# Attention scores issued in two halves over two steps, the bias of v on VectorE, two blocks projected back between the pairs

## The chip, the cores and the metric

One core of a Trainium2 chip. TensorE (PE) multiplies, VectorE (DVE), ScalarE (ACT) and GpSimd (POOL) work on its results, SyncE (SP) issues transfers; each takes its instructions in order and waits on semaphores. The metric is the device time of one execution in microseconds (us).

## The reference, cut to what matters

The program is a layer made of two halves around a sequence model. Each half (f1, f2) first runs attention with a sink on x of 4 batches x 512 rows x 128 columns: 16 query heads and 4 key and value heads of 64, a rotation of q and k, a window of 128 back, scores without the future.

```
h = _rmsnorm(x, attn_norm_w)
qkv = h @ qkv_w + qkv_b
q = _apply_rope(q, sin, cos); k = _apply_rope(k, sin, cos)
logits = q k^T / sqrt(DH), masked where (j > i) | (i - j > WINDOW)
denom_log = logaddexp(logsumexp(logits), attn_sink)
y = exp(logits - denom_log) @ v
y = y @ proj_w + proj_b
```

It is followed by a gated mixture of 32 experts; between the halves stand a window attention with a linear attention and an MLP. The change touches the attention with a sink alone.

## The kernel before

`sink_attention` (from line 340) is called once for each half. A batch has 4 blocks of 128 rows. Its work comes in two stages, written in order by hand for each engine.

`products` on TensorE makes ten chunks of q and k (two for k first, `ORDER`), each two matmuls of 512 columns, one with the weights and one with the rotated weights (lines 696 and 697). VectorE multiplies them by cosine and sine with the bias (448, 450); the sum of the two is made on VectorE for the chunks of `VECTOR_SUMS` (458) and on GpSimd for the others (564). ScalarE rounds the sum to float16 (610), and GpSimd subtracts to get the low part (556). After chunks 3 and 5 TensorE makes v of two blocks: a matmul of one row spreads the bias (715), and two more add h times the weights (719). ScalarE rounds v (602), VectorE makes its low part from the bank and the rounded part (463).

`pairs` has 32 steps, 8 for each block; a step is a pair of heads with the same key head. Block 0 has 128 keys, the others 256. TensorE scores four heads at a time, `score(m)`, which writes two banks that two steps read (a mask matmul with 742, three products of high and low parts with 747). VectorE takes the row maximum (483), ScalarE the exponentials (627), TensorE turns them (763), ScalarE rounds (642), VectorE subtracts for the low part (490), TensorE mixes with v (780, `mix`), and every second step VectorE takes the result out of its bank (499, `take`). After a block `scales` works out the denominators (516 to 519), and GpSimd scales the heads into y (572).

In TensorE's loop of the pairs the order of a step n is:

```
if n < NP and n % 2 and n // 2 + 2 < NM:
    pe.wait_ge(probed, b * NP + n + 1)
    score(n // 2 + 2)
if n < NP:
    turn(n)
if n >= 1:
    mix(n - 1)
```

In VectorE's it is the row maximum of step n + 1, the take if n is odd, the subtraction of step n - 1; in ScalarE's the exponentials of step n, the rounding of step n - 1.

The projection of a batch lies in the products of the next: after the chunks that `TURNS` names TensorE turns half a block of y (683, `turn_y`) into bank `av`, ScalarE copies it to yT (595, `copy_y`), and after those of `PROJECTS` TensorE projects a block (689). At the end VectorE adds the whole batch to u (439, `add_proj`). For the last batch the same work stands alone behind the pairs (here called the epilogue). A loop over batches runs `pairs(b)` and then `products(b + 1, b)` three times, with the first products ahead of it and the last pairs and the epilogue behind it.

Of the kernel before, what the change touches and what calls it, by code (L numbers as in the profile page):

```python
# [15 lines left out]
ALU = mybir.AluOpType  # L16
# [3 lines left out]
P = 128  # L20
# [319 lines left out]
def sink_attention(nc, g, S, tag, beside):  # L340
# [6 lines left out]
    with ExitStack() as ctx:  # L347
# [13 lines left out]
        one_row = sb("one_row", [1, P])  # L361
# [29 lines left out]
        v_made, ones = S(tag + "_v_made"), S(tag + "_ones")  # L391
# [10 lines left out]
        NM = NP // 2  # L402

# [3 lines left out]
        VALUES_MADE, VALUES_LOW = (3, 5), (5, 7)  # L407
        VECTOR_SUMS = (0, 1, 7, 9)
        TURNS = {1: (0,), 2: (1,), 3: (2,), 4: (3,), 5: (4,), 6: (5,), 7: (6,), 8: (7,)}
        PROJECTS = {3: 0, 5: 1, 7: 2, 9: 3}  # L410
# [6 lines left out]
        with nc.Block() as block:  # L417
            @block.vector
            def _(dve):
# [3 lines left out]
                dve.memset(one_row[:, :], 1.0).then_inc(ones, 1)  # L423
# [10 lines left out]
                def add_proj(b, first):  # L434
                    if first:
                        dve.wait_ge(u_made, 3)
                    dve.wait_ge(projected, b * BPS + BPS)
                    at = g.u[:, bass.DynSlice(b * BPS, BPS), :]
                    dve.tensor_tensor(at, misc[:, :].rearrange("p (i d) -> p i d", d=D), at, ALU.add).then_inc(added, 1)

                def rope(b, tail):

                    for k, ch in enumerate(ORDER):
# [15 lines left out]
                        if k in VALUES_LOW:  # L459
                            h = VALUES_LOW.index(k)  # L460
                            dve.wait_ge(v_rounded, b * 2 + h + 1)
                            at = (slice(None), slice(2 * h, 2 * h + 2), slice(None), slice(0, DH))
                            dve.tensor_tensor(v_low[at], v_banks[h][:, :].rearrange("p (j h e) -> p j h e", j=2, e=DH), v_high[at],
                                              ALU.subtract).then_inc(v_parted, 1)
                    if tail is not None:
                        add_proj(tail, True)

                def pairs(b, last):
# [7 lines left out]
                    def row_max(n):  # L476
# [3 lines left out]
                        dve.wait_ge(scored, b * NM + n // 2 + 1)  # L480
# [41 lines left out]
                    for n in range(NP + 2):  # L522
# [8 lines left out]
                        if n > PAIRS and n % PAIRS == 1:  # L531
                            scales(n // PAIRS - 1)
                        if n == NEXT_NORM and not last:
# [9 lines left out]
                add_proj(NB - 1, False)  # L543
# [40 lines left out]
            def _(act):  # L584
# [5 lines left out]
                def copy_y(b, j):  # L590
# [4 lines left out]
                    act.activation(yT[:, 4 * (j % 2):4 * (j % 2) + 4, :], av[:, :].rearrange("p (j q) -> p j q", q=P),  # L595
                                   ACT.Copy).then_inc(yT_ready, 1)

                def round_values(b, h, tail):
                    act.wait_ge(v_made, b * 2 + h + 1)
                    if tail is not None:  # L600
                        act.wait_ge(mixed, b * NP)
                    act.activation(v_high[:, 2 * h:2 * h + 2, :, 0:DH], v_banks[h][:, :].rearrange("p (j h e) -> p j h e", j=2, e=DH),
# [1588 lines left out]
```

## Time and profile before

| what | value |
|---|---|
| median of 3 runs | 1840.33 us (1839.35 to 1841.98) |
| profiled execution, its own time | 1839.82 us |
| its span, first to last instruction | 1838.0 us |
| mean granted clock of TensorE | 0.868 of full speed |
| busy: TensorE, VectorE, ScalarE, GpSimd | 1242.5, 1158.0, 824.6, 695.7 us |

Busy times are sums over the span; the stages have different limits, so they are read stage by stage. Of the span, the attention with a sink takes the stretches from about 30 to 439 us and from about 1124 to 1534 us.

### The profile page before, as it was taken

The numbers are of one execution on the slowest core, as the hardware profiler recorded it, in microseconds if no ns is written. First come the engines' busy times: TensorE is split into PE (matmuls) and PEld (weight loads), VectorE is DVE, ScalarE is ACT, GpSimd is POOL, SyncE is SP. The second block draws the span as 40 slices with busy tenths as digits, with TensorE's granted clock in tenths as the row PEclk, the third lists the DMA queues.
The fourth block names the chain that finished last, engine by engine and source line by source line (L and its number), as shares of the span: only waits on it lengthen the run. The fifth ranks groups of instructions, "written<-read, shape, count | busy, mean of one in ns | idle before, by whom it ended". The sixth has DMA issues, their size and how long they took to land. (4 is left out here: it accounts for less than half of the span.)

```text
span 1838.0 us, 34798 instructions
## 1 busy us (share of the span) xinstructions
PE 1242.5 (68%) x10657; PEld 848.7 (46%) x10740; DVE 1158.0 (63%) x2988; ACT 824.6 (45%) x1985; POOL 695.7 (38%) x746
## 2 busy tenths in 40 slices
PE   3787878885278717877777766687888875378700
PEld 1455545555156504646464542455555554266400
DVE  4775848583945437878788745866758573755422
ACT  1554647373244304656565531545546462345300
POOL 1523141410077656363634003422231410177475
PEclk9899999997589957989898977899999996599955
DMA  4400000000034711000000000000000000034712
GB/s 120 151 1 2 1 1 2 1 2 24 0 83 100 75 42 24 13 23 11 23 11 12 1 0 1 1 1 2 1 2 1 1 1 24 11 96 99 71 50 64
DMA packets 59888, 52.91 MB, mean 29 GB/s; under 512 B 13426, under 2 KB 51956, under 8 KB 59764
## 3 DMA queue, kind: packets, MB, share of 16 engines
q0 software_dynamic: 10240, 20.99, 7.2%
q1 hardware_dynamic: 47588, 29.16, 5.4%
q8 instruction: 83, 1.36, 0.3%
q10 hardware_dynamic: 1936, 1.07, 0.2%
q14 instruction: 41, 0.34, 0.1%
HBM read 33.36 MB, written 15.73 MB: 27 GB/s over the span
## 5 line engine op out<-in xcount | busy, mean ns | idle before, releaser
L627 ACT ACTIVATE f_probs<-bank,f_neg_max 128x256 f32<-128x256 f32 (+1 forms) x512 | 200.0, 446 | 45.6 <-DVE f_neg_max L483 38.1
L572 POOL TENSOR_TENSOR f_y<-f_raw,f_scale 128x1024 f32<-128x1024 f32 x32 | 60.9, 1903 | 419.5 <-DVE f_scale L519 419.5
L1094 POOL DMA_INDIRECT f_tile_rows<-rows,f_tile_tokens x192 | 184.1, 959 | 51.6 <-issue 49.7
L490 DVE TENSOR_TENSOR f_p_low<-bank,f_p_high 128x512 f16<-128x512 f32 (+1 forms) x256 | 158.5, 619 | 67.9 <-ACT f_p_high L642 67.3
L642 ACT ACTIVATE f_p_high<-bank 128x512 f16<-128x512 f32 (+1 forms) x256 | 140.1, 547 | 98.3 <-PE bank L763 98.2
L780 PE MATMUL bank<-f_v_low,f_p_high 128*128 128x65 f16 x896 | 109.6, 195 | 80.7 <-DVE f_p_low L490 79.8
L483 DVE TENSOR_REDUCE f_neg_max<-bank 128x2 f32<-128x512 f32 (+1 forms) x256 | 156.5, 615 | 10.1 <-PE bank L747 10.0
L763 PE MATMUL bank<-const,f_probs 128*128 128x128 f32 x896 | 154.0, 289 | 8.5 <-ACT f_probs L627 8.5
L1178 DVE COPY f_tile_actT<-bank 128x128 f32<-128x128 f32 x192 | 56.0, 291 | 138.3 <-PE bank L1142 137.6
L448 DVE SCALAR_TENSOR_TENSOR f_rope_a<-bank,qk_bias,const 128x512 f32<-128x512 f32 x80 | 59.8, 748 | 121.6 <-PE bank L697 121.6
L780 PEld LDWEIGHTS bank<-f_v_low,f_p_high 128*128 128x128 f16 x896 | 82.7, 97 | 113.8 <-DVE f_p_low L490 106.5
L1137 PE MATMUL bank<-w_up,f_tile_rowsT 128*128 x384 | 133.4, 431 | 0.0
L1162 ACT ACTIVATE f_tile_rowsT<-bank,col 128x128 f32<-128x128 f32 x192 | 70.6, 368 | 123.5 <-PE bank L1130 119.7
L1718 ACT ACTIVATE l_probs<-bank,l_neg_max 128x256 f32<-128x256 f32 (+1 forms) x256 | 100.5, 450 | 55.8 <-DVE l_neg_max L1465 54.7
L763 PEld LDWEIGHTS bank<-const,f_probs 128*128 128x128 f32 x896 | 95.0, 143 | 32.3 <-ACT f_probs L627 20.3
L780 PE MATMUL bank<-f_v_high,f_p_low 128*128 128x65 f16 x896 | 108.6, 195 | 0.0
L780 PE MATMUL bank<-f_v_high,f_p_high 128*128 128x65 f16 x896 | 107.6, 193 | 0.0
L1130 PE MATMUL bank<-const,f_tile_rows 128*128 128x128 f32 x192 | 60.8, 317 | 65.0 <-DMA f_tile_rows<-rows,f_tile_tokens 55.6
L610 ACT ACTIVATE f_q_high<-f_rope_a 128x512 f16<-128x512 f32 x64 | 40.3, 630 | 137.3 <-POOL f_rope_a L564 126.6
L564 POOL TENSOR_TENSOR f_rope_a<-f_rope_a,f_rope_b 128x512 f32<-128x512 f32 x48 | 60.8, 1268 | 98.0 <-DVE f_rope_b L450 97.9
L696 PE MATMUL bank<-f_hT,w_qk 128*128 128x512 f32 x160 | 87.1, 627 | 5.4 <-DVE f_rope_b L450 3.8
L556 POOL TENSOR_TENSOR f_k_low<-f_rope_a,f_k_high 128x512 f16<-128x512 f32 x16 | 18.5, 1156 | 182.4 <-ACT f_k_high L610 182.4
(300 smaller groups left out, 3676.7 us busy)
## 6 DMA issues: line engine op xcount, KB each, us to landing
expert_rows<-f_tile_y SPq DMA_DIRECT2D x192, 64.0 KB
w_up<-in_L_ffn_W_up SPq DMA_DIRECT2D x2, 2048.0 KB, 12.0
f_tile_rows<-rows,f_tile_tokens POOLq DMA_INDIRECT x192, 2.7
rows<-f_rms_rows SPq DMA_DIRECT2D x8, 256.0 KB, 2.6
l_own_a<-l_dup SPq DMA_DIRECT2D x16, 128.0 KB, 2.4
l_fetched_rows<-expert_rows,l_slots POOLq DMA_INDIRECT x64, 2.5
f_c_rows<-expert_rows,route_slot POOLq DMA_INDIRECT x64, 2.5
out_dram<-x SPq DMA_DIRECT2D x1, 1024.0 KB, 5.1
```

Of the source, the lines that this page charges most:

```text
L483: dve.tensor_reduce(at, scores[n % 4][:, 0:2 * w].rearrange("p (h k) -> p h k", h=2), AX.X, ALU.max, negate=True).then_inc(maxed, 1)
L490: dve.tensor_tensor(p_low[:, n % 2, 0:m // P, :], turned[n % 2][:, 0:m].rearrange("p (j q) -> p j q", q=P), p_high[:, n % 2, 0:m // P, :], ...
L572: pool.tensor_tensor(y[:, blk, :, :], raw[:, blk % 2, :, 0:DH], scale[:, blk % 2, :].unsqueeze(2).broadcast_to([P, HEADS, DH]), ALU.mult). ...
L627: last = act.activation(probs[:, n % 2, h, 0:w], scores[n % 4][:, h * w:(h + 1) * w], ACT.Exp, bias=neg[:, blk, col:col + 1])
L642: act.activation(p_high[:, n % 2, 0:m // P, :], turned[n % 2][:, 0:m].rearrange("p (j q) -> p j q", q=P), ACT.Copy).then_inc(p_rounded, 1)
L696: pe.matmul(ba[:, :], g.w_qk[:, ch, :], hT[:, :], start=True, stop=True)
L763: last = pe.transpose(turned[n % 2][:, at:at + P], probs[:, n % 2, h, j * P:(j + 1) * P], ident)
L780: last = pe.matmul(av[:, q * VW:(q + 1) * VW], p[:, n % 2, h * nk + j, :], vv[at], start=j == 0 and i == 0, stop=j == nk - 1 and i == 2)
L1094: pool.indirect_dma_start(out=rows[:, j, :], out_offset=None, in_=g.rows_dram, in_offset=bass.IndirectOffsetOnAxis(ap=idx[:, j:j + 1], axi ...
L1137: pe.matmul(b_up[(r8 - 1) % 2][:, 0:2 * DFF], rowsT[:, (r8 - 1) % 2, :], up, start=True, stop=True).then_inc(upped, 1)
L1162: act.activation(rowsT[:, r8 % 2, :], b_rows[r8 % 2][:, 0:P], ACT.Copy, scale=c.col("ffn_w")).then_inc(x_ready, 1)
L1718: last = act.activation(probs[:, n % 2, h, 0:w], scores[n % 2][:, h * w:(h + 1) * w], ACT.Exp, bias=neg[:, blk, pr, h:h + 1])
```

## The change

The scores of four heads are issued in two parts. `score(m, h)` does heads h of both banks: its own mask matmuls of half the width, then its three products. Part 0 stands in the odd step, part 1 in the even step behind it, each behind the step's turn and ahead of its mix. The row maximum waits for both parts.

The matmul that spreads the bias of v is gone. VectorE adds the bias while it takes v out of the bank into `hn` (there called `biased`), ScalarE rounds from there, a chunk later than before, and the subtraction for the low part, behind the same chunks as before, reads it too.

The first two blocks (`EARLY`) of a batch are turned, copied, projected and added to u within the pairs of the same batch, a block after they are scaled, through bank `misc`. The products of the next batch, and the epilogue, hold the other two. The copies to yT stand ahead of the rounding of the same chunk.

Left out below are names, a removed tile, and the two calls of `add_proj` and the loop of the epilogue's copies, which begin at block `EARLY`.

```
...
 NM = NP // 2
+biased = hn[:, :, :].rearrange("p i d -> p (i d)").rearrange("p (j h e) -> p j h e", j=2, e=DH)
...
-VALUES_MADE, VALUES_LOW = (3, 5), (5, 7)
+VALUES_MADE, VALUES_ADDED, VALUES_LOW = (3, 5), (4, 6), (6, 8)
 VECTOR_SUMS = (0, 1, 7, 9)
-TURNS = {1: (0,), 2: (1,), 3: (2,), 4: (3,), 5: (4,), 6: (5,), 7: (6,), 8: (7,)}
-PROJECTS = {3: 0, 5: 1, 7: 2, 9: 3}
+EARLY = 2
+TURNS = {2: (4,), 3: (5,), 5: (6,), 6: (7,)}
+PROJECTS = {4: 2, 8: 3}
 CHAIN = 4 * BPS
...
-        def add_proj(b, first):
-            if first:
+        def add_proj(b, blk):
+            if blk == 0:
                 dve.wait_ge(u_made, 3)
-            dve.wait_ge(projected, b * BPS + BPS)
-            at = g.u[:, bass.DynSlice(b * BPS, BPS), :]
-            dve.tensor_tensor(at, misc[:, :].rearrange("p (i d) -> p i d", d=D), at, ALU.add).then_inc(added, 1)
+            n = 1 if blk < EARLY else BPS - EARLY
+            dve.wait_ge(projected, b * BPS + blk + n)
+            at = g.u[:, bass.DynSlice(b * BPS + blk, n), :]
+            dve.tensor_tensor(at, misc[:, 0:n * D].rearrange("p (i d) -> p i d", d=D), at, ALU.add).then_inc(added, 1)
...
                     dve.tensor_tensor(at, at, rope_b[:, k % ROPES, :], ALU.add).then_inc(rope_summed, 1)
-                if k in VALUES_LOW:
-                    h = VALUES_LOW.index(k)
+                if k in VALUES_ADDED:
+                    h = VALUES_ADDED.index(k)
+                    dve.wait_ge(v_made, b * 2 + h + 1)
+                    if h:
+                        dve.wait_ge(v_parted, b * 2 + h)
+                    for j in range(2):
+                        last = dve.tensor_tensor(biased[:, j], v_banks[h][:, j * KVH * DH:(j + 1) * KVH * DH].rearrange("p (h e) -> p h e", e=DH),
+                                                 c.row_bv.rearrange("p (h e) -> p h e", e=DH), ALU.add)
+                    last.then_inc(v_added, 1)
+                if k + 1 in VALUES_LOW:
+                    h = VALUES_LOW.index(k + 1)
                     dve.wait_ge(v_rounded, b * 2 + h + 1)
-                    at = (slice(None), slice(2 * h, 2 * h + 2), slice(None), slice(0, DH))
-                    dve.tensor_tensor(v_low[at], v_banks[h][:, :].rearrange("p (j h e) -> p j h e", j=2, e=DH), v_high[at],
+                    dve.tensor_tensor(v_low[:, 2 * h:2 * h + 2, :, 0:DH], biased, v_high[:, 2 * h:2 * h + 2, :, 0:DH],
                                       ALU.subtract).then_inc(v_parted, 1)
             if tail is not None:
-                add_proj(tail, True)
+                add_proj(tail, EARLY)
...
                 k, half = divmod(pr, 2)
-                dve.wait_ge(scored, b * NM + n // 2 + 1)
+                dve.wait_ge(scored, b * NP + 2 * (n // 2) + 2)
                 w = keys(blk)
...
                     scales(n // PAIRS - 1)
+                if n > 2 * PAIRS and n < NP and n % PAIRS == 1 and n // PAIRS - 2 < EARLY:
+                    add_proj(b, n // PAIRS - 2)
                 if n == NEXT_NORM and not last:
...
                 act.wait_ge(projected, b * BPS + j // 2)
-            act.activation(yT[:, 4 * (j % 2):4 * (j % 2) + 4, :], av[:, :].rearrange("p (j q) -> p j q", q=P),
+            src = misc if j < 2 * EARLY else av
+            act.activation(yT[:, 4 * (j % 2):4 * (j % 2) + 4, :], src[:, :].rearrange("p (j q) -> p j q", q=P),
                            ACT.Copy).then_inc(yT_ready, 1)
...
         def round_values(b, h, tail):
-            act.wait_ge(v_made, b * 2 + h + 1)
+            act.wait_ge(v_added, b * 2 + h + 1)
             if tail is not None:
                 act.wait_ge(mixed, b * NP)
-            act.activation(v_high[:, 2 * h:2 * h + 2, :, 0:DH], v_banks[h][:, :].rearrange("p (j h e) -> p j h e", j=2, e=DH),
-                           ACT.Copy).then_inc(v_rounded, 1)
+            act.activation(v_high[:, 2 * h:2 * h + 2, :, 0:DH], biased, ACT.Copy).then_inc(v_rounded, 1)
...
             for k in range(NCH):
+                if tail is not None:
+                    for j in TURNS.get(k, ()):
+                        copy_y(tail, j)
                 act.wait_ge(rope_summed, b * NCH + k + 1)
...
                 act.activation(dst, rope_a[:, k % ROPES, :], ACT.Copy).then_inc(rope_rounded, 1)
-                if k in VALUES_MADE:
-                    round_values(b, VALUES_MADE.index(k), tail)
-                if tail is not None:
-                    for j in TURNS.get(k, ()):
-                        copy_y(tail, j)
+                if k in VALUES_ADDED:
+                    round_values(b, VALUES_ADDED.index(k), tail)
...
                     exp_sinks(n // PAIRS - 1)
+                j = n % PAIRS - 5
+                if n > PAIRS and n < NP and j in (0, 1) and n // PAIRS - 1 < EARLY:
+                    copy_y(b, 2 * (n // PAIRS - 1) + j)
                 if n == NEXT_TURN + 1 and not last:
...
                 pe.wait_ge(yT_ready, b * 2 * BPS + j)
+            if j % 2 == 0 and 0 < j <= 2 * EARLY:
+                pe.wait_ge(added, b * (EARLY + 1) + j // 2)
+            dst = misc if j < 2 * EARLY else av
             for q in range(4):
                 ch = 4 * (j % 2) + q
-                last = pe.transpose(av[:, q * P:(q + 1) * P], y[:, blk, 2 * ch:2 * ch + 2, :].rearrange("p h e -> p (h e)"), ident)
+                last = pe.transpose(dst[:, q * P:(q + 1) * P], y[:, blk, 2 * ch:2 * ch + 2, :].rearrange("p h e -> p (h e)"), ident)
             last.then_inc(y_turned, 1)
...
             pe.wait_ge(yT_ready, b * 2 * BPS + 2 * blk + 2)
+            at = max(blk - EARLY, 0)
             for ch in range(QCH):
-                last = pe.matmul(misc[:, blk * D:(blk + 1) * D], yT[:, ch, :], g.w_proj[:, ch, :], start=ch == 0, stop=ch == QCH - 1)
+                last = pe.matmul(misc[:, at * D:(at + 1) * D], yT[:, ch, :], g.w_proj[:, ch, :], start=ch == 0, stop=ch == QCH - 1)
             last.then_inc(projected, 1)
...
                     h = VALUES_MADE.index(k)
-                    if k == VALUES_MADE[0] and tail is None:
-                        pe.wait_ge(ones, 3)
-                    pe.matmul(v_banks[h][:, :].rearrange("p (j e) -> p j e", j=2), one_row[:, :],
-                              c.row_bv[0:1, :].unsqueeze(1).broadcast_to([1, 2, KVH * DH]), start=True, stop=False)
                     for j in range(2):
...
                         last = pe.matmul(v_banks[h][:, j * KVH * DH:(j + 1) * KVH * DH], hT[:, blk * P:(blk + 1) * P],
-                                         g.w_v[:, :], start=False, stop=j == 1)
+                                         g.w_v[:, :], start=True, stop=True)
                     last.then_inc(v_made, 1)
...
                     for j in TURNS.get(k, ()):
-                        if j == 0:
+                        if j == 2 * EARLY:
                             pe.wait_ge(taken, tail * NM + NM)
...
         def pairs(b, is_last):
-            def score(m):
+            def score(m, h):
...
                 if blk == 0:
-                    pe.wait_ge(lowered, b * NCH + KCH + 2 * k + 2)
-                if m < 2:
+                    pe.wait_ge(lowered, b * NCH + KCH + 2 * k + h + 1)
+                if m < 2 and h == 0:
                     pe.wait_ge(roped_parts, b * NCH + NCH - 1 + m)
...
                 banks = scores[2 * m % 4:2 * m % 4 + 2]
+                cols = slice(h * w, (h + 1) * w)
                 for bank in banks:
-                    pe.matmul(bank[:, 0:2 * w], ident_bf, mask, start=True, stop=False)
-                for h in range(2):
-                    for i, (q, kk) in enumerate(((q_low, k_high), (q_high, k_low), (q_high, k_high))):
-                        for half, bank in enumerate(banks):
-                            rows = slice(half * DH, (half + 1) * DH)
-                            last = pe.matmul(bank[:, h * w:(h + 1) * w], q[rows, 2 * k + h, blk * P:(blk + 1) * P],
-                                             kk[rows, k // 2, (blk + 1) * P - w:(blk + 1) * P], start=False, stop=h == 1 and i == 2)
+                    pe.matmul(bank[:, cols], ident_bf, mask[:, 0:w], start=True, stop=False)
+                for i, (q, kk) in enumerate(((q_low, k_high), (q_high, k_low), (q_high, k_high))):
+                    for half, bank in enumerate(banks):
+                        rows = slice(half * DH, (half + 1) * DH)
+                        last = pe.matmul(bank[:, cols], q[rows, 2 * k + h, blk * P:(blk + 1) * P],
+                                         kk[rows, k // 2, (blk + 1) * P - w:(blk + 1) * P], start=False, stop=i == 2)
                 last.then_inc(scored, 1)
...
                 pe.wait_ge(p_parted, b * NP + n + 1)
+                if n == 0:
+                    pe.wait_ge(ones, 2)
                 if half == 0 and m:
...
-            score(0)
-            score(1)
+            for m in range(2):
+                for h in range(2):
+                    score(m, h)
             for n in range(NP + 1):
-                if n < NP and n % 2 and n // 2 + 2 < NM:
-                    pe.wait_ge(probed, b * NP + n + 1)
-                    score(n // 2 + 2)
                 if n < NP:
                     turn(n)
+                if n and n // 2 + 1 + n % 2 < NM:
+                    score(n // 2 + 1 + n % 2, 1 - n % 2)
                 if n == NP - 1 and not is_last:
...
                     turn_rows(b + 1)
+                j = n % PAIRS - 4
+                if n > PAIRS and n < NP and n // PAIRS - 1 < EARLY:
+                    if j in (0, 1):
+                        turn_y(b, 2 * (n // PAIRS - 1) + j)
+                    if j == 2:
+                        project(b, n // PAIRS - 1)
...
         pairs(NB - 1, True)
-        for j in range(2 * BPS):
-            if j == 0:
+        for j in range(2 * EARLY, 2 * BPS):
+            if j == 2 * EARLY:
                 pe.wait_ge(taken, NB * NM)
...
```

## Rows read from the trace of the kernel before

**Rows 1.** Three stages: length, engines' busy us (instructions), granted clock, DMA share, GB/s.
```profile
125.20:165.90 40.70, 31.46 (x157) 18.89 (x156) 19.77 (x29) 12.78 (x21) 21.58 (x17) 0.98 0.01 2
165.90:224.50 58.60, 48.69 (x664) 33.47 (x670) 47.55 (x110) 40.35 (x101) 5.71 (x3) 0.98 0.01 2
418.20:438.60 20.40, 14.13 (x96) 12.04 (x96) 1.48 (x5) 4.78 (x8) 1.90 (x1) 0.92 0.00 0
```

**Rows 2.** Time order, TensorE, two steps: start, us, engine, line, operation [idle before].
```profile
99.26 0.59 PE L742 MATMUL bank<-const_bf 128*128 128x512 bf16 x2
99.79 0.28 PE L747 MATMUL bank<-f_k_high,f_q_low 64*128 64x256 f16 x2
...
100.35 0.27 PE L747 MATMUL bank<-f_k_high,f_q_high 64*128 64x256 f16 x2
100.55 0.66 PE L763 MATMUL bank<-const,f_probs 128*128 128x128 f32 x4
...
101.04 0.19 PE L780 MATMUL bank<-f_v_low,f_p_high 128*128 128x65 f16 x1
...
101.41 0.63 PE L763 MATMUL bank<-const,f_probs 128*128 128x128 f32 x4
...
102.62 0.20 PE L780 MATMUL bank<-f_v_low,f_p_high 128*128 128x65 f16 x1 [0.58 <-DVE f_p_low L490]
...
106.36 0.20 PE L780 MATMUL bank<-f_v_low,f_p_high 128*128 128x65 f16 x1 [0.58 <-DVE f_p_low L490]
```

**Rows 3.** Time order of the same stretch, ScalarE and VectorE.
```profile
101.24 0.60 ACT L642 ACTIVATE f_p_high<-bank 128x512 f16<-128x512 f32 x1 [0.94 <-PE bank L763]
...
101.74 0.83 ACT L627 ACTIVATE f_probs<-bank,f_neg_max 128x256 f32<-128x256 f32 x2
...
101.87 0.69 DVE L490 TENSOR_TENSOR f_p_low<-bank,f_p_high 128x512 f16<-128x512 f32 x1 [0.79 <-ACT f_p_high L642]
...
103.20 0.43 DVE L499 COPY f_raw<-bank 128x260 f32<-128x260 f32 x1
...
103.54 0.68 DVE L490 TENSOR_TENSOR f_p_low<-bank,f_p_high 128x512 f16<-128x512 f32 x1
...
104.14 0.68 DVE L483 TENSOR_REDUCE f_neg_max<-bank 128x2 f32<-128x512 f32 x1
```

**Rows 4.** Time order, TensorE, masks and first scores in block 0.
```profile
171.14 0.39 PE L742 MATMUL bank<-const_bf 128*128 128x256 bf16 x2
171.46 0.23 PE L747 MATMUL bank<-f_k_high,f_q_low 64*128 64x128 f16 x2
```

**Rows 5.** TensorE's groups in the products: busy us, mean ns, idle before.
```profile
L689 PE MATMUL bank<-w_proj,f_yT 128*128 128x128 f32 x64 | 7.9, 277 | 1.8 <-ACT f_yT L595 1.8
L683 PE MATMUL bank<-const,f_y 128*128 128x128 f32 x32 | 4.9, 276 | 4.6 <-ACT f_yT L595 4.6
...
L715 PE MATMUL bank<-row,f_one_row 1*128 1x512 f32 x4 | 2.2, 640 | 0.0
```

**Rows 6.** Time order, VectorE, from the scales to the next row maximum.
```profile
111.61 0.17 DVE L516 TENSOR_TENSOR f_den<-f_raw,f_sink_exps 128x16 f32<-128x16 f32 x1
...
112.41 0.68 DVE L483 TENSOR_REDUCE f_neg_max<-bank 128x2 f32<-128x512 f32 x1
```

**Rows 7.** Time order, TensorE in the products: turn of y, projection, next chunk.
```profile
135.84 0.60 PE L683 MATMUL bank<-const,f_y 128*128 128x128 f32 x4
136.28 1.95 PE L689 MATMUL bank<-w_proj,f_yT 128*128 128x128 f32 x16
138.07 1.02 PE L696 MATMUL bank<-f_hT,w_qk 128*128 128x512 f32 x2
```

**Rows 8.** The rotation's sum on VectorE, all 32: duration ns min/median/max.
```profile
L458 DVE TENSOR_TENSOR f_rope_a<-f_rope_a,f_rope_b x32: 691/1084/1560, 35.6 to 1453.5; 128x512 f32<-128x512 f32 x32
```

**Rows 9.** Time order, TensorE in the epilogue: turns of two blocks.
```profile
424.13 0.60 PE L683 MATMUL bank<-const,f_y 128*128 128x128 f32 x4
...
428.65 0.60 PE L683 MATMUL bank<-const,f_y 128*128 128x128 f32 x4
```

More of the change, by code:

```diff
@@ L360, in sink_attention @@
         rope_b = sb("rope_b", [P, ROPES, SEQ])
-        one_row = sb("one_row", [1, P])
         probs = sb("probs", [P, 2, 2, 2 * P])
@@ L390, in sink_attention @@
         rope_summed, rope_rounded = S(tag + "_rope_summed"), S(tag + "_rope_rounded")
-        v_made, ones = S(tag + "_v_made"), S(tag + "_ones")
+        v_made, v_added, ones = S(tag + "_v_made"), S(tag + "_v_added"), S(tag + "_ones")
         scored, maxed, probed = S(tag + "_scored"), S(tag + "_maxed"), S(tag + "_probs")
@@ L422, in _ @@
                 dve.memset(v_low[:, :, :, DH:VW], 0.0).then_inc(ones, 1)
-                dve.memset(one_row[:, :], 1.0).then_inc(ones, 1)
                 def rows_norm(b):
@@ L542, in _ @@
                 pairs(NB - 1, True)
-                add_proj(NB - 1, False)
+                add_proj(NB - 1, EARLY)
             @block.sync
@@ L809, in _ @@
                 pairs(NB - 1, True)
-                for j in range(2 * BPS):
-                    if j == 0:
+                for j in range(2 * EARLY, 2 * BPS):
+                    if j == 2 * EARLY:
                         pe.wait_ge(taken, NB * NM)
```

## The prediction

> **What bounds the kernel now.** Ask first how the stages follow one another, since shares over the whole span mix stages with different limits. The busy times by stage [rows 1] show the three that the edit touches, all in the attention of one half of the program, which runs twice (two halves, f1 and f2). One batch is a stage of pairs (58.6 us, row maximum of step 0 to the first rotation), then a stage of products (40.7 us, to the next row maximum), and after the fourth batch an epilogue (20.4 us). In products TensorE works 31.5 of 40.7 us, VectorE and GpSimd about half of it: TensorE and its waits set that stage. In pairs TensorE works 48.7 of 58.6, VectorE 47.6, ScalarE 40.4, and nobody is full: look there for a loop through several engines.
>
> Second view, the time order of TensorE in two steps of the pairs [rows 2], third that of ScalarE and VectorE in the same stretch [rows 3]. They close a loop. Turn of an odd step at 100.55, its rounding on ScalarE at 101.24 (0.69), the subtraction on VectorE at 101.87 (0.63), the mix at 102.62 (0.75), the mix lasts 0.37 (101.04 to 101.41), and then the masks and scores of four heads stand ahead of the next odd turn: 99.26 to 100.55, 1.29. Sum 3.73; the mixes at 102.62 and 106.36 are 3.74 apart. So the 1.29 us of scores lies on the loop, and TensorE idles 0.58 in front of the mix.
>
> Fourth view, TensorE's groups in the products [rows 5]: it waits 4.6 us ahead of the transposes of y and 1.8 ahead of the projection, each time for the copy of yT on ScalarE, which stands in order behind a rounding that waits for the rotation. Its bias matmuls take 2.2 us.
>
> **The change in the pairs.** Each step now issues its turn first, then the scores of two heads (a half), then the mix. A half is two masks of 256 columns, 0.32 at full clock (block 0 has that size, [rows 4]), and three pairs of matmuls 0.11 apart (99.79 to 100.35 is five such, [rows 2]) with 0.09 behind: 0.74. TensorE's own floor for two steps is 2 x (turn 0.49 + half 0.74 + mix 0.37) = 3.20. The old loop is cut, as the odd turn no longer stands behind scores that stand behind the mix.
>
> What is late next? The row maximum of an even step needs both halves, and in VectorE's order the take and the subtraction are queued behind it; the mix waits for these. New loop, from the even turn: turn 0.49, masks 0.32, to the last pair 0.22, that pair 0.27 and 0.03 to VectorE's start, together 1.33; row maximum 0.60 (I give it the 0.60 from start to start of its neighbour, 103.54 to 104.14, both 0.68 long); take 0.34; subtraction to mix 0.75; mix 0.37. Sum 3.39 against 3.74. The way over ScalarE is shorter: 1.33, row maximum 0.68, exponentials 0.83, 2.84 and two hand-overs, then the turn two steps on. Gain 0.35 in each of 12 double steps (blocks 1 to 3), 4.2; block 0 has half the keys and a loop of the same order, for its four double steps I take 0.3 each, 1.3 (bounds 0 and 2). Together 5.5 a batch. The bounds of a double step are the floor 3.20 and no gain at all, 3.74.
>
> Given back, a: the scales of a block, 0.80 on VectorE [rows 6], were under the 0.79 that VectorE idles at 101.87. Now the odd mix has 0.40 of slack and the take 0.14, which leaves about 0.25. With the new addition of one block's projection behind them in two of three cases (no row has a 128-column one; between 0 and the 0.68 of the 512-column subtraction, I take 0.3 as per-instruction time grows slower than width) 0.55. 0.25 + 2 x 0.55 = 1.35.
>
> Given back, b: two blocks' y are now turned and projected between the pairs. A turn of y is 0.44 (135.84 to 136.28) and a projection 1.79 (to 138.07) on TensorE [rows 7]. Two turns in one double step make it 3.20 + 0.88 = 4.08, the projection makes the next 4.99; over 3.39 that is 0.69 and 1.60, 2.29 a block, 4.6 a batch. If the pairs cover none of it, 2 x 2.67 = 5.3; if all, 0. The two copies on ScalarE fall where the exponentials have slack and cost nothing by this; without that cover they are at most the length of a 512-wide rounding, 0.60, each. Waits that come along (the shared bank must be emptied by the addition before the next block's turn) are met a whole block earlier.
>
> Pairs: -5.5 + 1.35 + 4.6 = +0.45 a batch, +4 us for eight batches (about -30 to +55 with all bounds).
>
> **The change in the products.** Removed from TensorE in the six such stages that follow pairs in a loop: bias 2.2, four turns of y 1.76, two projections 3.58, together 7.5. The copies of yT now go ahead of the rounding of the same step, and there is a chunk or more between turn and projection. Laying the order lists side by side from the first rotation on, each copy is done before TensorE asks for it, so the 4.6 + 1.8 goes too, but I leave 0.1 of it. VectorE gets four bias additions and GpSimd nothing; their loads of 19.8 and 21.6 us [rows 1] fit into the 26.9 that remain, with GpSimd the nearer. Gain 13.8 a stage, 82.8 for six. Bounds: work alone 7.5; all waits and work 14.0. What stands between the last product and the first score is untouched.
>
> One place speaks against this part. The subtraction that makes v_low read PSUM and SBUF, and now reads two SBUF tensors, as the sum of the rotation does; that sum takes 0.69 to 1.56 us for one and the same shape [rows 8], and its neighbours on VectorE, from PSUM, hold their 0.68 in all of [rows 3]. So v_low may cost 0.88 more, twice a stage, and VectorE then holds the next rotation, for which TensorE waits. By my layout both fall where VectorE has a gap, and I take nothing. The Trainium skill, "SBUF — State Buffer", section "SBUF: two separate sides", says that VectorE with two SBUF inputs and a GpSimd operation that reads SBUF exclude each other for a whole instruction; the spread of that sum agrees. By that rule, exposed each time, the sum would be 14 us higher; by the gap, as it stands.
>
> **First products and the epilogue.** The first products of each half lose 2.2 of bias on TensorE, but their end hangs on GpSimd's order; between 0 and 2.2 each, 1 taken: 2. The epilogue repeats every 4.52 us (turn at 424.13, at 428.65, [rows 9]) for a block; two of four blocks go: 9.04 each, 18.1 for two halves.
>
> **Sum.** +4 - 83 - 2 - 18 = -99 against the profiled execution's 1839.8 (span 1838.0, 1.8 around it): 1741. Its time is 0.03% under the median 1840.3, so the same figure stands for the median.
>
> **Rivals.** (a) Splitting the scores moves nothing: the wait for both halves gives the double step back at 3.74. For it, 0.35 is a small difference of a long sum; against it, the loop of before closes to 0.01 with the same rows. 44 us worse: 1785. (b) In products the waits on yT only move, to the rotation on VectorE and GpSimd: GpSimd's 21.6 of 26.9 leaves little room. Gain 9.4 in place of 13.8: 1767. (c) v_low excludes GpSimd each time, at 0.88 in 16 places: 1755. The rule of the skill named above is this one's. (d) The pairs run at TensorE's floor, 0.19 less in 96 double steps, and half of the 4.6 hides: 36 better, 1705. (e) Slower than before: VectorE and TensorE take turns in waiting. The row maximum waits for the second half, the subtraction of the step before stands behind it, and if the half then stands behind that subtraction's mix, turn, rounding, subtraction, mix, half and maximum come one after the other: 0.69 + 0.63 + 0.75 + 0.37 + 0.74 + 0.60, 3.78 a step, 7.56 a double step, some 400 us worse, 2140. It decides from a double step of 3.39 + 99/96 = 4.42 on. Against it: the half is issued ahead of that mix. (f) The work only moves from products to pairs and the total stays: 1840; the 14 us of idle and bias that disappear speak against it.
>
> **Chances and range.** Forecast 0.53 (alone 1722 to 1760), (a) 0.11, (b) 0.12, (c) 0.13, (d) 0.06, (e) 0.03, (f) 0.02. A measurement here tells 0.2%, 3.7 us, from no change: faster 0.95, same 0.02, slower 0.03. The range reaches from between (d) and the forecast, 1712, to (a), 1785; it leaves out (d), (e) and (f), 0.11, and the half of (a) that lies beyond it.
>
> **What would show it.** Products of some 27 us with TensorE waiting under 1 us for yT; mixes 3.4 apart in a double step without projection and about 5.0 in the one with it; bias matmuls gone; an epilogue near 11 us. Wrong it would be by a VectorE that waits for the rounding of v or for scores, by v_low of over 1 us in front of a late rotation, or by pairs of over 62 us.

## The result, and the profile after

After: 1772.36 us, median of four runs (1770.93 to 1773.83), against 1839.84 for the kernel before on the same chip, ratio 0.9632 [0.9615, 0.9649]. That is 67 us faster and inside the range of 1712 to 1785, but 31 us short of the 99 forecast, and outside the 1722 to 1760 that the forecast had for itself. The profiled execution took 1770.93 us (span 1769.1).

The eight batches of the two halves, cut at the first rotation, the row maxima of step 0, step 8 and step 30, and the next first rotation or the end, show where the 31 us went. Sums in us, from the two profiled executions:

| stretch | before | after | change | forecast |
|---|---|---|---|---|
| products, to the row maximum of step 0 | 289.9 | 207.8 | -82.1 | -85 |
| block 0, to that of step 8 | 96.2 | 105.6 | **+9.4** | **-10.4** |
| blocks 1 to 3, to that of step 30 | 321.8 | 343.5 | +21.7 | +14 |
| rest of the pairs and epilogues | 102.4 | 84.9 | -17.5 | -18.1 |

The misses are 2.9, 19.8, 7.7 and 0.6: 31.0. Two thirds lie in block 0, where the forecast had the wrong sign.

Windows of the kernel after (columns as in [rows 1]): products, block 0, blocks 1 to 3, epilogue of f1.

```profile
127.43:153.75 26.32, 23.95 (x121) 13.74 (x120) 22.05 (x33) 9.00 (x16) 20.05 (x16) 1.00 0.01 2
153.75:165.41 11.66, 8.53 (x100) 5.84 (x101) 7.05 (x20) 8.85 (x26) 1.86 (x2) 0.85 0.01 1
165.41:208.45 43.04, 40.51 (x560) 30.00 (x559) 34.45 (x79) 31.04 (x73) 5.71 (x3) 1.00 0.01 2
389.50:403.50 14.00, 10.84 (x48) 9.27 (x48) 1.10 (x6) 2.39 (x4) 1.90 (x1) 0.57 0.01 1
```

The two windows of the kernel before that answer to block 0 and to blocks 1 to 3:

```profile
165.89:176.48 10.59, 8.25 (x103) 5.17 (x103) 7.17 (x19) 6.99 (x23) 0.00 (x0) 0.91 0.01 2
176.48:216.69 40.21, 33.62 (x481) 23.73 (x486) 34.43 (x77) 29.30 (x71) 5.71 (x3) 1.00 0.01 2
```

The products fell from 40.70 [rows 1] to 26.32 us, and VectorE and GpSimd fill 22.05 and 20.05 of them. Block 0 grew although TensorE does hardly more there (8.53 for 8.25): ScalarE has 1.86 more, and the granted clock is 0.85 for 0.91. From the row maximum of step 0 to the first rotation the pairs of this batch take 62.44 us, where 58.60 stood [rows 1].

TensorE's groups in the products after (columns of [rows 5]):

```profile
L715 PE MATMUL bank<-f_hT,w_qk 128*128 128x512 f32 x16 | 8.4, 607 | 1.2 <-DVE f_rope_b L452 1.1
L708 PE MATMUL bank<-w_proj,f_yT 128*128 128x128 f32 x32 | 4.0, 278 | 0.0
L701 PE MATMUL bank<-const,f_y 128*128 128x128 f32 x16 | 2.4, 273 | 0.0
```

The waits for yT, 1.8 and 4.6 in [rows 5], are 0.0, and the bias group is gone. What TensorE waits for now is VectorE, which empties the rotation's banks: 1.1 us here and 0.9 ahead of the first masks.

VectorE's even row maxima of the same pairs, for the loop of [rows 2, 3] (start, length, what it waited for):

```profile
192.03 0.69 DVE L493 TENSOR_REDUCE f_neg_max<-bank 128x2 f32<-128x512 f32 x1 [0.64 <-PE bank L762]
196.09 0.69 DVE L493 TENSOR_REDUCE f_neg_max<-bank 128x2 f32<-128x512 f32 x1 [0.59 <-PE bank L762]
201.10 0.69 DVE L493 TENSOR_REDUCE f_neg_max<-bank 128x2 f32<-128x512 f32 x1 [0.93 <-PE bank L762]
204.87 0.68 DVE L493 TENSOR_REDUCE f_neg_max<-bank 128x2 f32<-128x512 f32 x1
208.45 0.69 DVE L493 TENSOR_REDUCE f_neg_max<-bank 128x2 f32<-128x512 f32 x1 [0.64 <-PE bank L762]
```

Double steps of 4.06 with the two turns of y (forecast 4.08), 5.01 with the projection (4.99), 3.77 with scales and addition (3.94) and 3.58 behind it (3.39), where 3.74 stood before. Block 0 is where to look.

**What happens at the start of block 0.** ScalarE after (start, length, wait):

```profile
153.52 0.63 ACT L625 ACTIVATE f_q_high<-f_rope_a 128x512 f16<-128x512 f32 x1 [1.03 <-DVE f_rope_a L460]
154.17 1.28 ACT L639 ACT_TABLE_LOAD   x1
155.47 1.14 ACT L639 ACTIVATE f_probs<-bank,f_neg_max 128x128 f32<-128x128 f32 x4
```

And before:

```profile
161.45 1.28 ACT L627 ACT_TABLE_LOAD   x1
166.35 1.14 ACT L627 ACTIVATE f_probs<-bank,f_neg_max 128x128 f32<-128x128 f32 x4 [3.62 <-DVE f_neg_max L483]
```

The load of the exponential's table stands here in both. Before, ScalarE was done with it 3.62 us before the exponentials could start, 0.46 behind the row maximum (165.89). After, the last chunk is rounded just ahead, the row maximum starts at 153.75, and the exponentials start 1.72 behind it: 1.26 more. That holds for four of the eight batches, the second and third of each half: 5.0 us. The last pairs of a half, behind the loop, have no load, and in the first pairs it was exposed before as well (1.28 us from 59.12, the row maximum at 58.37), with the exponentials 2.05 us behind the row maximum in both kernels:

```profile
60.42 1.14 ACT L627 ACTIVATE f_probs<-bank,f_neg_max 128x128 f32<-128x128 f32 x4
```

In the batch shown first, TensorE pays by waiting for the first turn:

```profile
156.22 1.13 PE L778 MATMUL bank<-const,f_probs 128*128 128x128 f32 x4 [2.82 <-ACT f_probs L639]
```

That turn takes 1.13 us where four such matmuls took 0.66 in [rows 2]: TensorE waited 2.82 us, and from about the end of that wait to 159.4 the granted clock was 0.50, its lower level (1.2 GHz).

### The profile page after: what moved, and what is told of

It reads as the page before. It is cut to its first block and busy times, and to the rows that moved or that the text cites. A ratio compares the mean times of both kernels' runs of the same rounds, so it can differ in the third digit from the quotient of the medians.

```text
span 1769.1 us, 35409 instructions
## 1 busy us (share of the span) xinstructions
PE 1246.4 (70%) x10929; PEld 865.8 (49%) x10964; DVE 1176.1 (66%) x3034; ACT 820.6 (46%) x1985; POOL 697.1 (39%) x746
## 5 line engine op out<-in xcount | busy, mean ns | idle before, releaser
L797 PE MATMUL bank<-f_v_low,f_p_high 128*128 128x65 f16 x896 | 112.3, 198 | 40.7 <-DVE f_p_low L500 37.7
L778 PEld LDWEIGHTS bank<-const,f_probs 128*128 128x128 f32 x896 | 100.2, 147 | 23.0 <-issue 15.7
L758 PE MATMUL bank<-const_bf 128*128 128x256 bf16 (+1 forms) x512 | 95.6, 271 | 6.8 <-DVE f_rope_b L452 6.4
L1599 POOL TENSOR_TENSOR l_outer<-l_feat,l_vv 128x1152 f32<-128x1152 f32 x16 | 39.7, 2480 | 127.0 <-DVE l_feat L1438 127.0
```

The costliest lines, as they stand in the source:

```text
L758: pe.matmul(bank[:, cols], ident_bf, mask[:, 0:w], start=True, stop=False)
L778: last = pe.transpose(turned[n % 2][:, at:at + P], probs[:, n % 2, h, j * P:(j + 1) * P], ident)
L797: last = pe.matmul(av[:, q * VW:(q + 1) * VW], p[:, n % 2, h * nk + j, :], vv[at], start=j == 0 and i == 0, stop=j == nk - 1 and i == 2)
```

## The experiments

Each was timed against the kernel before on its own chip (1834.8 to 1843.6 us there), so ratios are what to compare. The last columns are sums over eight batches in the profiled execution. What "theory A" and its rivals stand for is said in each expectation.

| kernel | us | ratio [95%] | products | block 0 | blocks 1-3 |
|---|---|---|---|---|---|
| after | 1772.4 | 0.9632 [0.9615, 0.9649] | 207.8 | 105.6 | 343.5 |
| the same again | 1771.8 | 0.9618 [0.9597, 0.9640] | 207.9 | 110.1 | 343.4 |
| scores back | 1811.4 | 0.9875 [0.9852, 0.9897] | 207.9 | 116.6 | 378.2 |
| none early | 1821.8 | 0.9929 [0.9908, 0.9951] | 292.0 | 98.3 | 304.1 |
| bias back | 1781.9 | 0.9670 [0.9653, 0.9687] | 222.2 | 105.0 | 343.5 |
| bias in bank | 1765.0 | 0.9622 [0.9599, 0.9645] | 204.9 | 102.0 | 343.4 |
| table once | 1762.5 | 0.9606 [0.9582, 0.9631] | 208.7 | 98.3 | 343.5 |
| split alone | 1839.4 | 0.9982 [0.9956, 1.0008] | 303.5 | 101.0 | 304.5 |
| three early | 1784.8 | 0.9686 [0.9671, 0.9702] | 203.2 | 108.3 | 343.6 |
| filled | 1759.9 | 0.9550 [0.9535, 0.9566] | 208.6 | 94.6 | 343.6 |
| best parts | 1754.6 | 0.9535 [0.9515, 0.9556] | 198.5 | 97.3 | 343.4 |
| all, filled | 1756.9 | 0.9537 [0.9517, 0.9557] | 200.1 | 102.9 | 343.7 |
| and sums | 1755.9 | 0.9535 [0.9514, 0.9556] | 200.9 | 99.6 | 343.5 |

Block 0 of one and the same program gave 105.6 and 110.1, so differences of a few us in that column are not read.

**Scores back.** The two halves together ahead of the odd turn, as before; the rest of the change kept.

```
 for n in range(NP + 1):
+    if n < NP and n % 2 and n // 2 + 2 < NM:
+        pe.wait_ge(probed, b * NP + n + 1)
+        for h in range(2):
+            score(n // 2 + 2, h)
     if n < NP:
         turn(n)
-    if n and n // 2 + 1 + n % 2 < NM:
-        score(n // 2 + 1 + n % 2, 1 - n % 2)
```

> The changed kernel (1772.4 us) with the scores of four heads issued where they were before, ahead of the odd step's turn; all else of the change stays. Theory A (the split works as forecast inside blocks 1 to 3; what is missing, some 31 us, is lost mostly at the start of the pairs): the double steps go back to 3.73 us, so 1785 to 1800 us. Theory B (the halves themselves are the loss: more small matmuls, a row maximum that waits for the second half): no change or faster, 1760 to 1774 us.

39 us more than the change, 34.7 of it in blocks 1 to 3: more than theory A gave (1785 to 1800), and theory B is out. A window of one batch there:

```profile
172.67:219.96 47.29, 42.00 (x556) 29.59 (x556) 35.04 (x80) 31.08 (x75) 5.71 (x3) 1.00 0.01 2
```

47.29 for 43.04. Both kernels have the halves' smaller matmuls, so 4.25 us a batch is what their places over two steps are worth. That is more than the splitting gives without early projection (2.07 a batch, below): in the old order the early work, with the halves' extra masks, costs 47.29 - 40.21 = 7.1 us a batch.

**None early.** All four blocks projected in the next products, with the old order lists, copies behind the rounding; splitting and v on VectorE kept.

```
-EARLY = 2
-TURNS = {2: (4,), 3: (5,), 5: (6,), 6: (7,)}
-PROJECTS = {4: 2, 8: 3}
+EARLY = 0
+TURNS = {1: (0,), 2: (1,), 3: (2,), 4: (3,), 5: (4,), 6: (5,), 7: (6,), 8: (7,)}
+PROJECTS = {3: 0, 5: 1, 7: 2, 9: 3}
```

> The changed kernel with all four blocks turned and projected in the next batch's products and in the epilogue, copies behind the rounding as before; halves and the bias on VectorE stay. Theory A: products get about 11 us longer in six places (+66), the epilogues 8 in two (+17), the pairs some 5 shorter in eight (-40): 1805 to 1820 us. Theory C (the early projection costs the pairs as much as it saves, and the gain of the change is from the halves and the bias): 1765 to 1780 us.

Windows: blocks 1 to 3 of one batch, then block 0 of two batches.

```profile
177.28:215.46 38.18, 35.37 (x512) 24.62 (x512) 33.52 (x77) 29.08 (x69) 5.71 (x3) 1.00 0.01 2
165.36:177.28 11.92, 11.41 (x116) 7.73 (x116) 7.24 (x18) 7.40 (x24) 0.00 (x0) 0.62 0.00 1
264.27:274.42 10.15, 8.34 (x116) 5.51 (x116) 7.16 (x18) 7.21 (x24) 0.00 (x0) 1.00 0.01 2
```

Blocks 1 to 3 are 38.15 a batch: the halves alone give 2.07, and the early work costs 43.04 - 38.15 = 4.9 (forecast 4.6, and 0.6 for the additions). Double steps without scales are 3.45. Products stay at 292.0, so nearly all of their gain comes with early projection and earlier copies, which no run parts. ("Split alone", below, has 303.5 with the bias on TensorE.) The time is just above theory A's 1805 to 1820; theory C is out. Two batches with the same instructions in block 0 show the price of the clock: 11.92 at 0.62 and 10.15 at 1.00.

**Bias back.** The matmul that spreads the bias on TensorE again, v rounded from its bank.

```
...
+pe.matmul(v_banks[h][:, :].rearrange("p (j e) -> p j e", j=2), one_row[:, :],
+          c.row_bv[0:1, :].unsqueeze(1).broadcast_to([1, 2, KVH * DH]), start=True, stop=False)
...
-    last = dve.tensor_tensor(biased[:, j], v_banks[h]...
...
```

> The changed kernel with the bias of v back on TensorE (a matmul of one row, 1.06 us, twice a batch), v rounded and split from its bank as before; halves and early projection stay. Ratio to the kernel before (the change itself: 0.963). Theory A (TensorE's last chunk starts the end of the products): it comes 2.1 us later in six stages, and VectorE's additions no longer stand there: 0.968 to 0.971. Rival (the additions on VectorE cost what the matmuls cost): 0.962 to 0.965.

```profile
127.57:156.32 28.75, 26.23 (x124) 14.23 (x123) 19.90 (x28) 9.04 (x16) 19.99 (x16) 1.00 0.01 2
```

28.75 for 26.32 in the loop: the 2.2 us of the bias count in full there. The ratio, 0.967, lies between the two forecasts (0.968 to 0.971 and the rival's 0.962 to 0.965), so it is the window that decides. The first products are 24.2 and 24.5, a little under the 24.97 with v on VectorE.

**Bias in bank.** VectorE writes biased v back to its PSUM bank, so v_low again has one PSUM input.

```
-biased = hn[:, :, :].rearrange("p i d -> p (i d)").rearrange("p (j h e) -> p j h e", j=2, e=DH)
+biased = [bank[:, :].rearrange("p (j h e) -> p j h e", j=2, e=DH) for bank in v_banks]
```

> The changed kernel with the biased v written back into its own PSUM bank, so that the subtraction for v_low reads PSUM and SBUF again instead of two SBUF tensors. Theory A (the last rotation waits for TensorE's last chunk, so the 1.65 us of v_low are not on the path; the last sum's 1.50 and what follows are): the subtraction falls from 1.65 to 0.68, the time only to 1765 to 1772 us. Rival (c) of the prediction (v_low held by GpSimd is paid at 0.9 in 16 places): 1756 to 1760 us.

All 16 subtractions, ns min/median/max: first the kernel after, then this one.

```profile
L473 DVE TENSOR_TENSOR f_v_low<-f_hn,f_v_high x16: 683/1646/1673, 46.8 to 1388.6; 128x512 f16<-128x512 f32 x16
```

```profile
L473 DVE TENSOR_TENSOR f_v_low<-bank,f_v_high x16: 678/681/694, 47.4 to 1377.2; 128x512 f16<-128x512 f32 x16
```

With two SBUF inputs ten of the 16 take 1.64 to 1.67 us and six, the first of each product in the loop, 0.68; with one from PSUM all take 0.68. In the products shown above, VectorE and, last, GpSimd:

```profile
141.48 0.68 DVE L473 TENSOR_TENSOR f_v_low<-f_hn,f_v_high 128x512 f16<-128x512 f32 x1
147.52 1.65 DVE L473 TENSOR_TENSOR f_v_low<-f_hn,f_v_high 128x512 f16<-128x512 f32 x1
145.89 2.73 POOL L568 TENSOR_TENSOR f_q_low<-f_rope_a,f_q_high 128x512 f16<-128x512 f32 x2
```

The long one starts inside GpSimd's subtractions (145.89 to 148.62), the short one while GpSimd is idle (to 141.64). So it is with all 16: the ten long ones start inside an instruction of GpSimd, the six short ones do not. The Trainium skill, "SBUF — State Buffer", section "SBUF: two separate sides", says that such a VectorE instruction and a GpSimd one that reads SBUF exclude each other for a whole instruction; the trace agrees. But products in the loop do not shorten (26.45 for 26.32; the last sum of the rotation takes 1.64 us there for 1.50), and the ratio does not move: the price is real and not on the path of the loop. Only the first products shorten, 24.97 to 23.13.

**Table once.** One exponential of one column, its result unused, on ScalarE ahead of the loop; the six loads at the head of the pairs are then gone.

```
 scale_rows(0)
+act.activation(sink_exps[:, 0, 0, 0:1], ident[:, 0:1], ACT.Exp)
 round_chunks(0, None)
```

> The changed kernel with one exponential of one column ahead of the loop over batches on ScalarE, so that the table load at the head of the loop (1.28 us, in three of four batches of each half) may fall away. Theory A (the load now stands between the last rounding and the first exponentials, and TensorE waits for them): loads ahead of the pairs gone, 1.3 us or more in six batches, with TensorE's clock falling less: 1756 to 1766 us. Theory B (block 0 is slow by its halves, the load is hidden as before): 1770 to 1774 us.

ScalarE at the start of the same block 0:

```profile
153.88 0.63 ACT L625 ACTIVATE f_q_high<-f_rope_a 128x512 f16<-128x512 f32 x1 [1.03 <-DVE f_rope_a L460]
154.54 1.14 ACT L639 ACTIVATE f_probs<-bank,f_neg_max 128x128 f32<-128x128 f32 x4
```

The exponentials follow the rounding at once. Block 0 is 98.3, 7.3 and 11.8 under the two profiles of the change, although the clock did not rise as theory A had it (0.70 for 0.85 in this batch). The exposed load is one cause. The ratio alone would not show it: its interval overlaps with those of the change.

**Split alone.** Only the scores split, on the kernel before (`score(m, h)` and TensorE's order of the change).

> The kernel before with the scores in two halves over two steps and nothing else of the change. By the prediction's sum, 5.5 us less 0.75 for the scales in each of eight batches, 38 us: ratio 0.979. By theory A as the run without early projection shows it (2.1 us in blocks 1 to 3, nothing in block 0): 17 us, ratio 0.991.

Both forecasts missed: the ratio can't be told from 1. Blocks 1 to 3 give their 2.07 a batch (17.3 in all), but products cost 13.6 more, and block 0, within its scatter, 4.8. TensorE in these products, for [rows 7]:

```profile
129.06 0.66 PE L683 MATMUL bank<-const,f_y 128*128 128x128 f32 x4 [2.80 <-ACT f_yT L595]
130.63 1.92 PE L697 MATMUL bank<-f_hT,w_rot 128*128 128x512 f32 x2
137.20 3.49 PE L689 MATMUL bank<-w_proj,f_yT 128*128 128x128 f32 x16
```

The projection takes 3.49 us where [rows 7] have 1.95: from 130.2 to 140.4, behind a wait of 2.80, the granted clock was 0.50. Lower clocks in the products (0.88 to 0.96 in the six) take back what the pairs gave. The wait alone does not explain them, as the kernel before has the same one ahead of [rows 7], with a clock of 1.00 behind it:

```profile
131.52 0.66 PE L683 MATMUL bank<-const,f_y 128*128 128x128 f32 x4 [2.80 <-ACT f_yT L595]
```

With early projection these waits are gone, and the products in the loop have 1.00.

**Three early.** Three blocks projected in the pairs.

```
-EARLY = 2
+EARLY = 3
-TURNS = {2: (4,), 3: (5,), 5: (6,), 6: (7,)}
-PROJECTS = {4: 2, 8: 3}
+TURNS = {3: (6,), 5: (7,)}
+PROJECTS = {7: 3}
...
-if n > 2 * PAIRS and n < NP and n % PAIRS == 1 and n // PAIRS - 2 < EARLY:
+if n > 2 * PAIRS and n % PAIRS == 1 and n // PAIRS - 2 < EARLY:
```

> The changed kernel with three blocks projected between the pairs instead of two, one left for the next products and the epilogue. By the rows after the change: pairs 2.5 us longer in eight batches, epilogues 4.5 shorter in two, products shorter by at most 2.7 in six, if TensorE still sets their end (then ratio 0.960 to 0.963), and by nothing if the end hangs on VectorE and GpSimd (then 0.967 to 0.969).

```profile
131.31:156.73 25.42, 21.36 (x97) 11.22 (x96) 22.63 (x32) 7.78 (x14) 19.86 (x16) 0.97 0.01 2
```

TensorE lost 2.6 us of work (23.95 to 21.36), the products only 0.9, so TensorE alone no longer sets them; that the rotation does is argued from VectorE's 22.63 of 25.42. The end of the pairs grew from 7.75 to 10.45, so two blocks are better.

**Filled.** "Table once", and 14 transposes of the identity into a free bank behind the first scores, for TensorE's wait.

```
+for _ in range(14):
+    pe.transpose(av[:, 0:P], ident, ident)
```

> The changed kernel with the single table load, and with 14 transposes of the identity into a free bank behind the first scores of a batch, where TensorE waits some 2 us for the first exponentials; they add work and change no result. Theory A (TensorE's wait lets its clock fall to 1.2 GHz, and block 0 runs at that level): granted clock of block 0 from 0.6 to 0.8 up to near 1.0 in the batches behind a loop, block 0 from some 11 to 10.3 us there, ratio lower by 0.002 to 0.006 than with the single load alone (0.961). Rival (block 0 is set by the chain through VectorE and ScalarE): within 0.002 of 0.961.

Block 0 of the second batch of f1, first of "table once", then of this kernel; the transposes are all that differs:

```profile
154.10:165.40 11.30, 9.86 (x100) 6.74 (x101) 7.23 (x20) 7.79 (x25) 1.87 (x2) 0.70 0.01 1
```

```profile
155.01:165.45 10.44, 8.49 (x111) 6.24 (x112) 7.04 (x19) 7.57 (x25) 1.88 (x2) 1.00 0.01 2
```

Added work made it faster: 1.00 granted for 0.70, and 10.44 us for 11.30. Five of the six later batches have a clock of 1.00, the sixth 0.85; with "table once" they have 0.58 to 0.83. Their blocks 0 take 58.4 us in sum for 63.3. The clock is the second cause. The ratios differ by 0.0056, about 10 us; the traces show 3.7 of these, as the first batch of f1 is 1.2 longer, and the two were timed on different chips.

**The change again.**

> The changed kernel itself once more, as the yardstick for the three beside it on the same chip: ratio 0.961 to 0.965. Its products and blocks 1 to 3 should repeat to 0.1 us; block 0 may not, as theory A lays its length to TensorE's granted clock.

The time repeats; block 0 of the second and third batch of f1 was 11.66 us at 0.85 in the first profile and is 13.02 and 13.60 at 0.61 and 0.62 here, while products and blocks 1 to 3 agree to 0.1 us in their sums. What scatters is the clock in block 0.

**Best parts.** "Table once", "bias in bank", and the last projection behind the last chunk.

```
-PROJECTS = {4: 2, 8: 3}
+PROJECTS = {4: 2, 9: 3}
```

> The changed kernel with the single table load, the biased v in its bank, and the last projection behind the last chunk instead of ahead of it (TensorE then has 1.8 us of work while the last rotation runs on VectorE). Theory A (the end of the products is a chain of VectorE's last rotation, a sum that GpSimd holds, a rounding and the first exponentials): the last chunk 1.8 us earlier and v_low 1 us shorter bring the first row maximum forward by 1.0 to 1.5 us in six batches: ratio 0.950 to 0.956. Rival (TensorE's amount of work sets that end, and it has not changed): 0.958 to 0.961.

```profile
125.39:150.79 25.40, 23.06 (x107) 13.36 (x106) 21.10 (x32) 9.09 (x16) 19.72 (x16) 1.00 0.01 2
150.79:160.94 10.15, 8.34 (x116) 5.51 (x115) 7.15 (x20) 7.54 (x25) 1.82 (x2) 1.00 0.01 2
1197.91:1210.88 12.97, 10.32 (x115) 7.21 (x115) 7.23 (x20) 7.79 (x25) 1.86 (x2) 0.74 0.00 1
```

The fastest kernel here, level with "filled" by their intervals. Products lose another 0.9 each, the first ones 1.8. In f1 block 0 has its 10.15 at full clock without any filling; in f2 it takes 12.97 at 0.74, and the clock is not all of that. In f2 TensorE stands still inside the first scores, waiting for nothing that the profile shows:

```profile
1199.86 0.23 PE L763 MATMUL bank<-f_k_high,f_q_low 64*128 64x128 f16 x2 [1.90 <-issue]
```

The first turn then starts 2.72 us behind the row maximum, where it is 1.21 in f1, and the clock of 0.50 comes behind it (1201.3 to 1208.1). The third batch of f2 has the same, 1.98 us.

**All, filled; and sums.** "Best parts" with the 14 transposes; then also the sum of chunk 8 on VectorE (`VECTOR_SUMS = (0, 1, 7, 8, 9)`).

> The kernel of the run before it with the 14 transposes behind the first scores. Theory A (clock): 0.002 to 0.005 below that run, block 0 at a granted clock near 1.0. Rival: within 0.001 of it.

> The kernel of the run before it with the sum of chunk 8 on VectorE too. Theory A (the last sum waits for GpSimd's sum of chunk 8 and is then held by it): VectorE gets 0.7 to 1.5 us more, but no longer waits, the last sum falls from 1.5 towards 0.7 us: 0.000 to 0.004 below that run. Rival (VectorE's own load sets the end): 0.002 to 0.004 above.

Neither gains. With the last projection moved, TensorE has work there already, and the transposes stand in the way of the first turn. ScalarE behind it, and the window:

```profile
155.35 0.38 ACT L654 ACTIVATE f_p_high<-bank 128x256 f16<-128x256 f32 x1 [2.06 <-PE bank L779]
...
151.70:163.82 12.12, 9.91 (x130) 7.00 (x129) 7.16 (x20) 7.57 (x25) 1.87 (x2) 1.00 0.00 1
```

12.12 us at a clock of 1.00: this delay is the filling itself.

## Why the prediction was right, and where it was not

**Products: right, to the last digit by luck.** The six in the loop lost 82.8 us, the figure forecast, and by its steps: waits on yT gone, bias counted in full ("bias back" +2.4), VectorE close behind ("three early"). But the stage came out at 26.3 us for 26.9, and the six before, from 37.9 to 42.1, were 40.1 in the mean, not the 40.7 of [rows 1]; the two cancel. Rival (b) is out: by it the stage would be 31.3 us. The whole time, 1772, lies nearest to (b)'s 1767, but that is not how it came about.

**First products: mis-sized.** "Between 0 and 2.2 each, 1 taken" gave +0.8 and -0.1. Two long v_low stand on the path there, which the prediction put at nothing: with v_low at 0.68 the stage is 23.13 ("bias in bank"), 1.84 shorter and 1.0 and 1.9 under the kernel before.

**v_low: half right.** The rise of 0.88 was allowed for, and 0.97 came in ten of the 16 places. That "both fall where VectorE has a gap" holds in the loop as far as the time goes, by "bias in bank", and not in the first products. Rival (c), which pays it in all 16, is out.

**Loop of the pairs: right in form, too often counted.** A plain double step is 3.45 ("none early") for 3.39, and those with turns and projection are within 0.02. The gain of 0.35 was counted in "each of 12 double steps (blocks 1 to 3)". The first, coming out of block 0, takes 3.07 where it took 2.85, the last drains in both kernels, and those in between gain some 0.3 less the scales: 2.07 a batch in place of the 3.45 that 4.2 less three scales of 0.25 makes. Rival (a) is out by the same run. The pairs as a whole passed the 62 us that the prediction named as a sign of being wrong (62.44): block 0 is 2.4 us above its forecast there and blocks 1 to 3 are 1.1 us above theirs.

**Block 0: wrong in sign.** Two steps failed. "For its four double steps I take 0.3 each, 1.3": at full clock the halves give 0.17 to 0.66 a batch (10.15 for 10.32, 8.17 for 8.83, "none early"). And "what stands between the last product and the first score is untouched": the instructions were, their cover was not. The table load had 3.2 to 3.6 us of slack in four batches because TensorE was late; making TensorE earlier exposed it, 1.26 us in each, 5.0 by the trace ("table once", which takes it from the two first batches too, is 7.3 and 11.8 below the two profiles). The clock adds to that: 1.8 us between 0.62 and 1.00 with the same instructions (same run). The parts don't add up to the us, as block 0 of one program scatters by 4.5.

**Epilogue: nearly right in sum.** 17.5 for 18.1, of which the ends of the pairs in the loop give 0.7. The epilogue of f1 fell from 20.40 to 14.00 us, that of f2 from 21.51 to 11.32, where 9.04 each was forecast. In f1 both projections ran at the lower clock:

```profile
392.26 3.78 PE L708 MATMUL bank<-w_proj,f_yT 128*128 128x128 f32 x16 [0.69 <-ACT f_yT L608]
```

What stays open is why the clock falls behind some waits and not behind others of the same length, and why TensorE stands still inside the first scores in f2.

## What to carry to other kernels

When a stage is shortened by taking waits out of its leading engine, list what the other engines did inside those waits, table loads and last roundings above all: these are the next path. Count a loop's gain only in the rounds that are in steady state, and check the granted clock behind every wait that the new order leaves. A cost that is real (v_low's 0.97 us) can still lie off the path, and a run that removes it alone tells.

## What the runs showed of the hardware

- Block 0 with the same instructions took 10.15 us at a granted clock of 1.00 and 11.92 at 0.62. Fourteen transposes whose result nobody uses, put into TensorE's wait, brought the clock of five in six batches to 1.00, from 0.58 to 0.83. A wait alone doesn't tell: behind the same wait of 2.80 us the clock was 1.00 in the kernel before and 0.50 in "split alone", where lower clocks took back a gain of 17 us.
- The table load of 1.28 us was made at the head of the pairs in each of the six turns of the loops; a single exponential ahead of each loop removed all six.
- A 128x512 subtraction with two SBUF inputs took 1.64 to 1.67 us when it started inside an instruction of GpSimd and 0.68 when GpSimd was idle; with one input in PSUM it took 0.68 each time.
